# A two-layer graph network on one core: GpSimd converts every fourth adjacency chunk, and layer 0 runs five groups ahead

**Profiler page.** The page is one execution under the profiler, slowest core; times in us unless marked ns, Lnnn a source line. Parts: engine busy times, 40 slices in busy tenths (PEclk is TensorE's granted clock), DMA queues, the critical chain, the costliest instruction groups (busy, mean ns, idle before and its releaser), DMA issues.

```text
span 370.0 us, 6940 instructions
## 1 busy us (share of the span) xinstructions
PE 345.1 (93%) x2822; PEld 273.8 (74%) x2822; DVE 200.3 (54%) x732; ACT 164.9 (45%) x205; POOL 12.0 (3%) x24
## 2 busy tenths in 40 slices
PE   2979949969999999999999999999999999999993
PEld 1747724846867886886887688768896888888882
DVE  3335794665754734634551572157204999660875
ACT  2348838959549536658565645310011223310200
POOL 7000000000000000000000110000000000000000
PEclk9999987999999999999999999999999999999998
DMA  8999997999969906997998397000000021201010
GB/s 279 392 406 409 410 409 260 387 410 385 407 256 347 413 27 203 355 342 291 345 318 310 112 347 281 3 2 2 2 0 2 16 100 58 113 2 58 24 64 28
DMA packets 23455, 79.31 MB, mean 214 GB/s; under 512 B 2704, under 2 KB 3360, under 8 KB 23424
## 3 DMA queue, kind: packets, MB, share of 16 engines
q1 hardware_dynamic: 21456, 72.16, 52.0%
q0 software_dynamic: 1968, 6.71, 4.9%
HBM read 74.67 MB, written 4.19 MB: 213 GB/s over the span
## 4 chain that ended last, share of the span: by engine, by line
PE 86%; DVE 6%; DMA 5%; SPq 1%; issue 1%; ACT 0%
PE work L662 38%; PE acc L662 12%; PE L L709 9%; PE L L662 6%; DMA arena<-adjT_dram 5%; PE S L644 4%; PE L L598 4%; PE T L709 3%; PE T L662 2%; PE S L662 2%; PE S L655 2%; PE L L694 1%; SPq L170 1%; PE acc L612 1%; PE T L694 1%; DVE yhl L355 1%
## 5 line engine op out<-in xcount | busy, mean ns | idle before, releaser
L662 PE MATMUL work<-yhl,mask 128*128 128x256 f16 x1312 | 147.0, 273 | 0.0
L662 PEld LDWEIGHTS work<-yhl,mask 128*128 128x128 fp8e4 x1312 | 128.4, 98 | 16.6
L229 ACT ACTIVATE mask<-arena 128x1024 fp8e4<-128x1024 int32 x95 | 98.0, 1054 | 40.2 <-DMA arena<-adjT_dram 40.1
L662 PE MATMUL acc<-yhl,mask 128*128 128x256 f16 x384 | 44.6, 273 | 0.0
L662 PEld LDWEIGHTS acc<-yhl,mask 128*128 128x128 fp8e4 x384 | 37.0, 98 | 7.4 <-issue 3.0
L229 ACT ACTIVATE mask<-mask 128x1024 fp8e4<-128x1024 int32 x33 | 33.8, 1052 | 7.1 <-DMA mask<-adjT_dram 7.1
L235 ACT CAST x1T_hi<-T 128x512 f16<-128x512 f32 x8 | 4.7, 586 | 64.0 <-PE T L694 64.0
L394 DVE TENSOR_TENSOR x1T_lo<-T,x1T_hi 128x512 f16<-128x512 f32 x8 | 5.5, 690 | 49.5 <-ACT x1T_hi L235 49.5
L598 PE MATMUL L<-w,x0T 128*128 128x256 f32 x128 | 31.6, 397 | 0.2 <-DMA w<-w0T_dram 0.2
L270 ACT ACTIVATE mask<-mask,shift,rstd 128x256 f32<-128x256 f32 x20 | 10.4, 590 | 39.0 <-DVE shift L550 39.0
L598 PEld LDWEIGHTS L<-w,x0T 128*128 128x128 f32 x128 | 24.4, 198 | 4.2 <-DMA w<-w0T_dram 0.6
(11 more groups left out here) (130 smaller groups left out, 338.0 us busy)
## 6 DMA issues: line engine op xcount, KB each, us to landing
arena<-adjT_dram SPq DMA_DIRECT2D x95, 512.0 KB, 6.0
mask<-adjT_dram SPq DMA_DIRECT2D x33, 512.0 KB, 7.8
mask<-xtile_dram POOLq DMA_DIRECT2D x7, 512.0 KB, 8.2
out_dram<-mask SPq DMA_DIRECT2D x10, 256.0 KB, 2.1
x0T<-xT_dram POOLq DMA_DIRECT2D x3, 512.0 KB, 7.4
mask<-xtile_dram SPq DMA_DIRECT2D x1, 512.0 KB, 4.5
mask<-wc_dram POOLq DMA_DIRECT2D x1, 512.0 KB, 12.5
out_dram<-spare SPq DMA_DIRECT2D x2, 256.0 KB, 2.0
```

Of the source, the lines that this page charges most:

```text
L229: nc.scalar.activation(mask8[:, o:o + CT * IW], stage[slot_of(n)], ACT.Sign, saturate=False).then_inc(S["mask_ready"], 1)
L662: last = mm(dst, mask8[:, o:o + P], yhl[:, (2 * j + part) * D:(2 * j + part + 1) * D], start=(clear and part == 0), stop=(stop and part == ...
```

**Starting point.**

| what | value |
|---|---|
| median of 3 runs | 375.1 us (375.08 to 375.21) |
| the profiled execution | 371.8 us, span 370.0 us |
| TensorE busy | 345.1 us (93%) |
| VectorE, ScalarE, GpSimd busy | 200.3, 164.9, 12.0 us |
| bytes moved by the loads, by slices of 9.25 us from 9 to 46 us | 392 to 410 GB/s |
| ScalarE's conversion of a chunk (L229) | 128 of them, 1.05 us each; idle before them 47.2 us, all of it for loads |
| TensorE waits for the first chain's x1 (L694) | 5.2 us, once |
| TensorE waits for converted chunks (L644) | 2.5 us in all, 1.4 us the longest |

**Computes.**

```python
# layer 0
s = adj_f @ x[:, 0]
s = jnp.where(jnp.sum(adj, axis=1) > 0, s, 0)
l0 = relu(x @ w_self.T + s[:, None] * jnp.sum(w_neigh, axis=1)[None, :])
x = layernorm(x + l0)
# layer 1
mask = (adj > 0)
deg = jnp.sum(mask, axis=1, keepdims=True)
agg = mask @ x / jnp.maximum(deg, 1.0)
self_f = x @ W_self + b_self
nb_f = agg @ W_nb + b_nb
l1 = relu(jnp.concatenate([self_f, nb_f], axis=-1) @ W_comb + b_comb)
x = layernorm(x + l1)
```

**Modification.** GpSimd converts chunks 6, 10, 14, ... (`by_pool`), and ScalarE the others; the two count on semaphores of their own. Layer 0 runs five groups ahead: products 8 and 9 (group 4) go behind the last two chunks of group 0, those of groups 5, 6 and 7 behind the column sums of groups 0, 1 and 2. The turned x of groups 5, 6 and 7 has three buffers (`x_turned`), and that of group 5 is loaded at the start. Turns 8 and 9 and the bias product each go one or two chunks earlier. VectorE copies the products 8 and 9 before the bias, no longer behind the first chain. GpSimd's late loads of x and its two copies stand between its conversions.

```diff
@@ -29,13 +29,13 @@
 SLOTS = 4
 MORE = 3
 EARLY = 5
-LEAD = EARLY - 1
+LEAD = EARLY
 GD = TPG * D
 
 
-TURN_BEHIND = {0: [2], 1: [3], 3: [4], 5: [5], 7: [6], 8: [7], 13: [8], 14: [9]}
-PRODUCT_BEHIND = {1: [2], 3: [3], 5: [4], 7: [5], 10: [6], 12: [7]}
-FOLD_AT, MAXIMA_AT, BIAS_AT = 9, 11, 15
+TURN_BEHIND = {0: [2], 1: [3], 3: [4], 5: [5], 7: [6], 8: [7], 12: [8], 13: [9]}
+PRODUCT_BEHIND = {1: [2], 3: [3], 5: [4], 7: [5], 10: [6], 12: [7], 14: [8], 15: [9]}
+FOLD_AT, MAXIMA_AT, BIAS_AT = 9, 11, 13
 AHEAD = 6
 
 SPLIT_BEHIND = {0: (9, 12, 14), 1: (9, 12, 14), 2: (9, 12, 14), 3: (10, 13, 15), 4: (11, 14, 15), 5: (15, 15, 15),
@@ -81,6 +81,9 @@
         spare = sb("spare", [P, GD], F32)
         x1T_hi = [sb("x1T_hi%d" % p, [P, 2 * D], F16) for p in range(2)]
         x1T_lo = [sb("x1T_lo%d" % p, [P, 2 * D], F16) for p in range(2)]
+
+
+        x_turned = {5: selfs[:, :], 6: x0T[:, :], 7: quarter(7, 0)}
 
 
         x_in = [quarter(5, 3)] + [quarter(6, e) for e in range(4)] + [quarter(0, 1), quarter(4, 1), quarter(5, 1)]
@@ -144,15 +147,16 @@
         def of_tile(banks, k):
             return banks[k // 2][:, (k % 2) * D:(k % 2 + 1) * D]
 
-        names = """w0_in comb_in xc_in wn_in ident_in raw_in bcomb_in xT_in ones_set prep xs_ready
+        names = """w0_in comb_in xc_in wn_in ident_in raw_in bcomb_in ones_set prep xs_ready
             turned xT_taken l0_ready l0_taken wprod_ready wprod_taken wmax_ready wsum_ready wscale_steps
-            wscale_ready wparts_ready bcs_ready bias_steps biasb_ready mask_ready s_ready srow_ready comb_ready
+            wscale_ready wparts_ready bcs_ready bias_steps biasb_ready mask_ready pool_mask_ready s_ready srow_ready comb_ready
             comb_taken scol_ready dmax_ready rdeg_ready nb_scale_ready pre_ready u_ready st_ready mv_ready
             inv_steps rstd_ready x1_ready tp_ready x1hi_ready x1lo_ready l1_ready yhi_ready ylo_ready l1_taken
             row_ready row0_ready own_ready own_moved fin_ready v_ready z_ready st2_ready mv2_ready
             rstd2_ready shift_ready act_out out_ready out_done""".split()
         S = {n: sem(n) for n in names}
         adj_in = [sem("adj%d" % k) for k in range(SLOTS + MORE)]
+        xT_got = {g: sem("xT_got%d" % g) for g in range(EARLY, GROUPS)}
         x_got = [sem("x_got%d" % g) for g in range(GROUPS)]
 
         def slot_of(n):
@@ -161,6 +165,15 @@
 
         def uses(n):
             return [m for m in range(n + 1) if slot_of(m) == slot_of(n)]
+
+        def by_pool(n):
+
+            return n % 4 == 2 and n > 2
+
+        def converted(engine, n):
+
+            count = len([m for m in range(n + 1) if by_pool(m) == by_pool(n)])
+            engine.wait_ge(S["pool_mask_ready" if by_pool(n) else "mask_ready"], count)
 
         block = ctx.enter_context(nc.Block())
 
@@ -176,7 +189,7 @@
             for n in range(1, GROUPS * CHUNKS):
                 if len(uses(n)) > 1:
 
-                    sp.wait_ge(S["mask_ready"], uses(n)[-2] + 1)
+                    converted(sp, uses(n)[-2])
                 load(n, slot_of(n))
             for n, g in enumerate(FINAL_ORDER[:-1]):
                 for h in range(2):
@@ -202,23 +215,59 @@
             pool.dma_start(biasb[:, :], bcomb[0:1, :].broadcast_to((P, D))).then_inc(S["bcomb_in"], 16)
             for e in range(3, EARLY):
                 pool.dma_start(x_in[e], xtile[e]).then_inc(x_got[e], 16)
-            for g in range(EARLY, GROUPS):
-
-                pool.wait_ge(S["l0_ready"], 2 * g)
-                pool.dma_start(x0T[:, :], xT[g]).then_inc(S["xT_in"], 16)
-
-            pool.wait_ge(S["row0_ready"], 4)
-            pool.dma_start(x_in[5], xtile[5]).then_inc(x_got[5], 16)
-            pool.wait_ge(S["row_ready"], 4)
-            pool.dma_start(x_in[6], xtile[6]).then_inc(x_got[6], 16)
-            pool.wait_ge(S["row_ready"], 5)
-            pool.dma_start(x_in[7], xtile[7]).then_inc(x_got[7], 16)
-
-            pool.wait_ge(S["l1_taken"], TPG)
-            nc.gpsimd.tensor_copy(own_end[0], own[0]).then_inc(S["own_moved"], 1)
-            pool.wait_ge(S["row0_ready"], 6)
-            pool.wait_ge(S["tp_ready"], 4)
-            nc.gpsimd.tensor_copy(x1_end[1], x1[1]).then_inc(S["own_moved"], 1)
+            pool.dma_start(x_turned[5], xT[5]).then_inc(xT_got[5], 16)
+            def convert(g, c):
+                n = g * CHUNKS + c
+                pool.wait_ge(adj_in[slot_of(n)], 16 * len(uses(n)))
+                o = (g * JT + c * CT) * IW
+                nc.gpsimd.tensor_copy(mask8[:, o:o + CT * IW], stage[slot_of(n)], saturate=False
+                                      ).then_inc(S["pool_mask_ready"], 1)
+
+            def turned_x():
+
+                pool.wait_ge(S["l0_ready"], 2 * EARLY)
+                pool.dma_start(x_turned[6], xT[6]).then_inc(xT_got[6], 16)
+
+                pool.wait_ge(S["wprod_ready"], 4)
+                pool.wait_ge(S["wparts_ready"], 4)
+                pool.dma_start(x_turned[7], xT[7]).then_inc(xT_got[7], 16)
+
+            def late_x(g):
+
+                if g == 5:
+                    pool.wait_ge(S["row0_ready"], 4)
+                else:
+                    pool.wait_ge(S["row_ready"], g - 2)
+                pool.dma_start(x_in[g], xtile[g]).then_inc(x_got[g], 16)
+
+            def move_homes():
+
+                pool.wait_ge(S["l1_taken"], TPG)
+                nc.gpsimd.tensor_copy(own_end[0], own[0]).then_inc(S["own_moved"], 1)
+                pool.wait_ge(S["row0_ready"], 6)
+                pool.wait_ge(S["tp_ready"], 4)
+                nc.gpsimd.tensor_copy(x1_end[1], x1[1]).then_inc(S["own_moved"], 1)
+                pool.wait_ge(S["own_moved"], 2)
+
+            for g in range(GROUPS):
+                if g == GROUPS - 3:
+
+                    converted(pool, g * CHUNKS - 1)
+                    pool.wait_ge(S["x1_ready"], TPG)
+                if g == GROUPS - 2:
+                    pool.wait_ge(S["x1_ready"], TPG * EARLY)
+                if g == GROUPS - 1:
+                    pool.wait_ge(S["biasb_ready"], 1)
+                    pool.wait_ge(S["wparts_ready"], 4)
+                    pool.wait_ge(S["l0_ready"], 2 * GROUPS)
+                    move_homes()
+                for c in range(CHUNKS):
+                    if by_pool(g * CHUNKS + c):
+                        convert(g, c)
+                if g == 0:
+                    turned_x()
+                if EARLY - 1 <= g < GROUPS - 1:
+                    late_x(g + 1)
 
         @block.scalar
         def _(act):
@@ -243,16 +292,20 @@
 
             for g in range(GROUPS):
                 if g == GROUPS - 3:
+
+                    converted(act, g * CHUNKS - 2)
                     act.wait_ge(S["x1_ready"], TPG)
                 if g == GROUPS - 2:
                     act.wait_ge(S["x1_ready"], TPG * EARLY)
                 if g == GROUPS - 1:
                     act.wait_ge(S["biasb_ready"], 1)
                     act.wait_ge(S["wparts_ready"], 4)
+                    act.wait_ge(S["l0_ready"], 2 * GROUPS)
                 for c in range(CHUNKS):
                     if g == GROUPS - 1 and c == CHUNKS // 2:
                         act.wait_ge(S["own_moved"], 2)
-                    convert(g, c)
+                    if not by_pool(g * CHUNKS + c):
+                        convert(g, c)
                     if g >= 1:
                         split, first, last = SPLIT_BEHIND[g - 1]
                         if c == split:
@@ -380,7 +433,7 @@
                 if g == 2:
                     dve.wait_ge(S["row0_ready"], 2)
                 elif g == 3:
-                    dve.wait_ge(S["l0_ready"], 2 * GROUPS)
+                    dve.wait_ge(S["l0_ready"], 2 * (GROUPS - 1))
                 elif g == 4:
                     dve.wait_ge(S["row_ready"], 3)
                 for k in range(TPG):
@@ -476,6 +529,8 @@
                                                ).then_inc(S["wparts_ready"], 1)
             take_xT(8)
             take_xT(9)
+            take_l0(4, 0)
+            take_l0(4, 1)
             dve.wait_ge(S["wprod_ready"], 4)
             dve.wait_ge(S["bcomb_in"], 16)
             nc.vector.tensor_tensor(biasb[:, :], acc0[1][:, 0:D], biasb[:, :], ALU.add).then_inc(S["bias_steps"], 1)
@@ -586,16 +641,16 @@
                 if g < EARLY:
                     pe.wait_ge(S["xT_taken"], n + 1)
                 elif half == 0:
-                    pe.wait_ge(S["xT_in"], 16 * (g - EARLY + 1))
+                    pe.wait_ge(xT_got[g], 16)
                 if n >= 2:
                     pe.wait_ge(S["l0_taken"], n - 1)
-                if g >= EARLY and half == 0:
+                if g > EARLY and half == 0:
 
                     pe.wait_ge(S["l1_taken"], TPG * (g - LEAD))
                 for k in range(2):
                     for h in range(DH):
                         o = h * IW + (2 * half + k) * P
-                        last = mm(L0_BANK[half][:, k * D:(k + 1) * D], x0T[:, o:o + P],
```

(9 more changed lines are left out.)

**After the run.** The kernel now needs 1.6% more time.

The changed kernel takes 379.9 us (median of 4 runs, 379.0 to 381.9) against 375.1 us before: a ratio of 1.0164, with a 95% interval of 1.0112 to 1.0216. The kernel is slower by 1.6%. The ratio is estimated from the executions within 1.5% of each kernel's fastest and is not the quotient of the medians, which is 1.0128.

A forecast was written before the change was run, and what follows sets the result against it. TensorE was taken to bound the kernel from about 80 us on, waiting earlier for chunks and VectorE's first chain. Terms: -3.6 + 1.8 + 2.1 + 1.0 - 1.0 = +0.3 us; forecast 375.4 us, range 372.8 to 377.6.

The forecast's parts named there:

- the conversions: Early part: conversion by GpSimd frees ScalarE, which waits for data there, so the forecast gave it nothing.
- a second idle gap: Way to be slower: VectorE's serial copies idle TensorE again, clock falls, load costs 1.3 us; 376.7 us; slower 0.37.
- the credit: TensorE's idle 50 to 54 us: more work there keeps the clock up, saving about 2 us, half counted: -1.0 us.
- VectorE's serial steps: Before the first column step: copy of product 9, bias steps, copy of sums; about +2.1 us exposed.
- The pair: Two layer-0 products on the chain at 122 us go away, as later pairs move one group earlier: -3.6 us.
- the moved product 9: Product 9 now stands before the first column step on TensorE: +1.75 us.
- the early load: Turned x of group 5, 512 KB, joins the saturated loads before chunk 7: up to +1.3 us, +1.0 in the sum.

**Why the prediction was wrong.**

The forecast was 375.4 us, no change that matters, in a range up to 377.6 us; the kernel took 379.9 us, a ratio of 1.0164 to the kernel before.

**The main cause: conversions on GpSimd hold up VectorE in the first two chains, and TensorE's clock falls behind it.** The prediction valued the conversions at nothing, because ScalarE was waiting for loads. That ScalarE gains nothing was right (its waits for loads grew from 47.2 to 83.2 us), but the step failed: it looked only at the engine that was relieved, not at what GpSimd's work does to VectorE, whose serial chain for each group sets when TensorE can go on. With all conversions back on ScalarE the kernel was only 0.37% slower than before (0.06 to 0.67%), about 376.5 us and inside the forecast's range; with GpSimd converting from group 3 on alone it was 0.38%. So 1.26 of the 1.64 points, about 4.7 us, are the conversions in groups 0 to 2; put alone into the kernel before, the conversions cost 1.39%. In the trace a bias step of 0.29 us lasted 2.43 us under two conversions, and two instructions of the second chain lasted 1.0 us instead of 0.16. The two conversions came together because GpSimd's list put a load that waits for product 9 (the second half of the layer-0 product of group 4) in front of them; no run tried another place.

That GpSimd's work holds up VectorE without any late chunk was shown by unread copies on GpSimd in a kernel in which no chunk passes through it: they lengthened the second chain by 1.2 us and the time by 0.7 points. Not all of the price is explained by it: in the fastest kernel of the study (368.9 us without them) the conversions cost 7.3 us, and in its trace VectorE lost under 1 us, while TensorE ran longer at its lower clock behind both chains; why the clock fell there stays open.

**The clock was counted with the wrong sign.** The prediction credited 1 us, since more work in TensorE's idle time would keep its clock up; it named a second idle gap as the way to be slower, at 376.7 us. That gap came, and longer than the forecast's 2.1 us: TensorE waited 4.3 us in front of the first column step, the product that brings a group's sums into columns, and 3.4 us in the second chain (1.7 us before). From 20 to 100 us the mean granted clock fell from 0.96 to 0.87, about 21 us at 1.2 GHz instead of 6; with ScalarE converting it was 0.94, so the credit was not earned there either. With the unread copies a stall of 1.2 us was followed by 1.7 us lost at the lower level, so a stall on VectorE can cost more than its length.

**VectorE's serial steps were sized right without GpSimd.** The forecast was that the copy of product 9, the bias steps and the copy of the sums, in a row before the column step, expose 2.1 us; measured were 2.2 us of waiting with ScalarE converting, 4.3 us with GpSimd. (The copy of the sums was hidden behind product 8 as well, from 44.85 to 45.54 us, not exposed as the prediction says; its sum counts all three, as it should.) But mending that order gave no time: 0.39% above before with the order mended, 0.37% with the order as it was. In the traces the first chain's turns came 2.8 us earlier with it, and 1.7 us of that went with a fall of the clock behind the second chain; the rest stays open.

**The pair is saved.** Forecast 3.6 us, and the stretch from the column step of group 3 to that of group 4 shrank from 30.1 to 26.5 us. The conversions, the moved product 9 and the early load gave it all back. With products 10 and 11 in the idle time of the first chain, products 8 and 9 left where they were, the turned x loaded later and ScalarE converting, the kernel took 368.9 us, 1.35% less than the kernel before, which took 372.9 us beside it. With ScalarE converting, the load later and the copy of the sums put before that of product 9, but product 9 still in front of the column step, it was 0.67% less. These two differ by 0.7 points, about 2.5 us (their intervals just touch), beside the forecast 1.75 us for product 9 in front.

**The early load stays partly open.** Forecast up to 1.3 us. In the traces it delays the first column step by 1.6 to 3.1 us; the time follows only in some kernels. One unread load in the kernel before changed the time by 0.0% (-0.3 to +0.4%), two by +0.44%; in the kernel of 368.9 us the load cost 0.6 points, in the one with product 9 in front 1.06, in the changed kernel nothing that shows. A price of 0 to 4 us by what else the kernel waits for is what the runs give; one figure for it they don't.

**What to carry to other kernels.**

Before moving work to GpSimd, look at what VectorE does at that moment: if a chain of short VectorE instructions sets when TensorE goes on, each conversion may add its own length to it, and a freed ScalarE that waited for data pays nothing back. Look also at what stands in front of that work in GpSimd's list: a load that waits there lets the conversions behind it pile up and come together. Work that fills an idle stretch is worth its time only if nothing is moved in front of the step that opens the stretch; here the same pair of products cost time in one order and gave 1.35% in the other. Where TensorE's clock falls after waits, count a stall with the slower stretch behind it.

**What the runs showed that was not expected.**

- A VectorE instruction on 128x4 elements lasted 2.37 us beside two conversions of 1.05 us each, in the kernel with VectorE's order mended: neither its size nor its 0.16 us elsewhere says what a conversion can cost it.
- GpSimd is held up as well: conversions of 1.04 us took up to 2.68 us in the kernel after.
- The early load of 512 KB took 19.8 us to land in the kernel after, 7.7 us in the kernel that issues it after product 5, with ScalarE converting.
- The same waits of 1.72 and 1.28 us in the second chain were followed by a fall of the clock in a kernel with ScalarE converting and the sums copied before product 9, and by none in the same kernel with the changed kernel's order. What decides it, these runs don't tell.
